# Three output projections of the first half moved into the seam ahead of the second half's attention, and the first half's routing moved between that attention's last mixes

**Trace summary.** The page is one execution under the profiler, slowest core; times in us unless marked ns, Lnnn a source line. Parts: engine busy times, 40 slices in busy tenths (PEclk is TensorE's granted clock), DMA queues, the critical chain, the costliest instruction groups (busy, mean ns, idle before and its releaser), DMA issues.

```text
span 227.9 us, 3950 instructions
## 1 busy us (share of the span) xinstructions
PE 187.4 (82%) x1476; PEld 93.7 (41%) x1476; DVE 172.3 (76%) x281; ACT 61.2 (27%) x141; POOL 45.5 (20%) x69
## 2 busy tenths in 40 slices
PE   0159566679889999999989999899987796899980
PEld 0012121122213423344555334424776345899970
DVE  0447879999998999788999985897733772888730
ACT  1000000000001629422110011669431204566640
POOL 7860000000002010000000001283000150366651
PEclk9999988999999999999999999999999599999996
DMA  6899999999999999999997705951000013220000
GB/s 176 319 405 420 423 420 421 424 420 419 419 373 419 408 411 420 415 424 402 390 358 270 275 0 171 424 228 61 6 3 0 0 48 76 74 67 26 15 25 0
DMA packets 13007, 57.28 MB, mean 251 GB/s; under 512 B 2657, under 2 KB 5379, under 8 KB 7741
## 3 DMA queue, kind: packets, MB, share of 16 engines
q1 hardware_dynamic: 10964, 54.85, 61.2%
q0 software_dynamic: 1088, 2.12, 2.7%
q10 hardware_dynamic: 936, 0.08, 0.3%
HBM read 52.47 MB, written 5.02 MB: 252 GB/s over the span
## 4 chain that ended last, share of the span: by engine, by line
PE 49%; DVE 21%; DMA 11%; issue 8%; SPq 3%; ACT 3%; POOL 2%; DVEq 0%; POOLq 0%
DVE ring L673 14%; PE bank L1013 13%; DMA ring<-in_w_main 9%; PE bank L1245 6%; PE bank L1255 5%; PE bank L1113 4%; PE bank L1177 3%; PE bank L1080 3%; PE bank L1162 2%; PE bank L1122 2%; PE bank L1144 2%; PE bank L1097 2%; PE bank L1090 2%; POOL sorted_rows L501 1%; SPq L383 1%
## 5 line engine op out<-in xcount | busy, mean ns | idle before, releaser
L1013 PE MATMUL bank<-ring,xT 128*64 128x512 f32 (+1 forms) x320 | 81.7, 642 | 25.1 <-DVE ring L673 14.4
L673 DVE TENSOR_TENSOR ring<-ring,maskt 128x2048 f32<-128x2048 f32 (+1 forms) x39 | 85.3, 2227 | 9.5 <-DMA ring<-in_w_main 9.4
L1013 PEld LDWEIGHTS bank<-ring,xT 128*64 128x64 f32 (+1 forms) x320 | 21.3, 144 | 77.0 <-DVE ring L673 34.7
L508 POOL DMA_DIRECT2D h_rows<-hraw x4 | 2.4, 605 | 117.1 <-ACT hraw L553 117.1
L519 POOL DMA_INDIRECT out_tower<-kraw,ks x15 | 17.0, 1133 | 21.0 <-DVE kraw L981 13.3
L553 ACT ACTIVATE hraw<-bank 128x512 f32<-128x512 f32 x2 | 1.2, 600 | 70.7 <-DVE stats L677 70.7
L636 ACT ACTIVATE cum<-bank,att 128x128 f32<-128x128 f32 x60 | 17.1, 369 | 9.2 <-PE bank L1245 9.1
L501 POOL DMA_INDIRECT sorted_rows<-rows,slot_i x8 | 11.6, 1452 | 32.0 <-DVE slot_i L759 30.2
L1245 PE MATMUL bank<-gl,att 128*128 128x128 f32 x120 | 16.2, 278 | 1.6 <-ACT gl L626 1.5
L1245 PEld LDWEIGHTS bank<-gl,att 128*128 128x128 f32 x120 | 14.6, 192 | 2.4 <-ACT gl L626 2.1
L1021 PE MATMUL bank<-restart,ones_bf 128*128 128x512 bf16 x53 | 14.0, 418 | 0.0
(11 more groups left out here) (158 smaller groups left out, 220.6 us busy)
## 6 DMA issues: line engine op xcount, KB each, us to landing
ring<-in_w_main SPq DMA_DIRECT2D x38, 1024.0 KB, 11.7
sorted_rows<-zero_rows SPq DMA_DIRECT2D x4, 726.0 KB, 16.3
ring<-in_w1b SPq DMA_DIRECT2D x1, 2064.0 KB, 8.1
ring<-in_w SPq DMA_DIRECT2D x1, 2048.0 KB, 13.0
maskt<-in_m_main SPq DMA_DIRECT2D x3, 512.0 KB, 13.9
xT<-in_x_t SPq DMA_DIRECT2D x1, 1248.0 KB
ring<-in_w_main SPq DMA_DIRECT2D x2, 512.0 KB
ks<-sorted_rows SPq DMA_DIRECT2D x15, 66.0 KB, 1.8
```

What stands on the lines that cost most here:

```text
L673: nc.vector.tensor_tensor(v[:, r:r + step], v[:, r:r + step], m, ALU.mult).then_inc(masked, 1)
L1013: mm = nc.tensor.matmul(sums(half)[s * B:(s + 1) * B, :], xT[0:k, t, :], v[0:k, i, s * NU:(s + 1) * NU, :], start=(t == GT - 1), stop=(t = ...
```

**Old kernel.**

- median of 3 runs: 229.31 us (228.94 to 229.6)
- the profiled execution, its own time: 229.71 us
- its span in the trace: 227.9 us
- mean granted TensorE clock: 0.969
- TensorE (PE) busy: 187.4 us, 82%
- VectorE (DVE) busy: 172.3 us, 76%
- ScalarE (ACT) busy: 61.2 us, 27%
- GpSimd (POOL) busy: 45.5 us, 20%
- chain that ended last, by engine: PE 49%, DVE 21%, DMA 11%, issue 8%

**Reference program.**

```python
W = weight * mask[None, :, :]                      # 16 x 5000 x 128
h = einsum('bg,egp->bep', x, W) + bias             # tokeniser: the 42 MB of weights are streamed

a = layernorm(h) / norm * gamma                    # attention, 8 heads of 64
q, k, v = split(a @ w_qkv + b_qkv)
a_cum = cumprod(clip(sigmoid(a @ w_a + b_a)))      # along the tokens
q, k = q * scale * a_cum, k / max(a_cum, 1e-8)
h = h + where(causal, q @ k.T, 0) @ v @ w_out + b_out

logits = layernorm(h) @ Ws + bs                    # feed-forward, one of 8 experts for each token
e = argmax(softmax(logits))
h = h + max(softmax(logits)) * (gelu(layernorm(h) @ W1[e] + b1[e]) @ W2[e] + b2[e])
```

**Change tried.** The stream keeps only the first of the four projections of the first half, ahead of its last chunk; eight chunks in a row stand behind the last mix. The other three projections follow the last chunk, in the seam, and the filler there goes from 12 matmuls to 1. VectorE adds the residual and takes its moments in the seam, where the routing stood. Transposes of the rows, logits, `choose` and `ranks` of the first half go between the mixes of the second half's attention, and `slots`, with the scatter on GpSimd, behind its last mask. The counts of the first half move from bank 2 to bank 4, its transposes from bank 1 to bank 2. ScalarE's pieces (`take_h1T`, `row_scale`, `softmax_exp`) move with them.

```diff
 PE_AHEAD = {"start": 1, "norm": 0, "gates": 2, "keys": 0, "values": 1, "first": 1, "pair0": 2, "pair1": 1, "pair2": 3,
-            "pair3": 1, "project": 5, "h1T": 3}
+            "pair3": 8}
 DVE_AHEAD = {"start": 1, "norm": 3, "clip0": 0, "scan0": 1, "clip1": 0, "scan1": 0, "first": 1, "pair0": 2,
-             "pair1": 1, "pair2": 3, "pair3": 4, "project": 0}
+             "pair1": 1, "pair2": 3, "pair3": 4}
-WARM_NORM = 12
+WARM_NORM = 1
...
# GpSimd: the scatter of the first half's rows
-                if half:
-                    spread_half(0)
...
+            spread_half(0)
             spread_half(1)
...
# ScalarE
-                if half:
-                    act.wait_ge(lg_ps, half)
                 nc.scalar.activation(xnT[:], norm_bank(half), ACT.Copy, scale=gamma_sb[:, 0:1]).then_inc(xnT_done, 1)
-                if half:
-                    softmax_exp(0)
...
                 key(0)
+                if half:
+                    row_scale(0)
                 invert(0)
...
+                    if half and hp == 1:
+                        take_h1T(0)
...
                     nc.scalar.activation(aoT[:, hp, :], bank[1], ACT.Copy).then_inc(ao_done, 1)
+                    if half and hp == 2:
+                        softmax_exp(0)
...
# VectorE
                 if half:
-                    choose(0)
-                    row_parts(0)
-                    dve.wait_ge(cnt_ps, 1)
-                    tiles_before(region)
-                    link(nc.vector.tensor_tensor(region[:], region[:], room[:], ALU.add))
-                    probability(0)
-                    slots(0)
+                    add_rows(0)          # residual, moments, var2
                 after("norm")
...
                 for hp in range(HP):
+                    if half and hp == HP - 1:
+                        choose(0)
                     mask_scores(hp)
...
-                (residual, after("project"), moments, var2 of this half, after("route"))
+                after("rest")
+                if half:
+                    row_parts(0)
+                    dve.wait_ge(cnt_ps, 1)
+                    tiles_before(region, 0)
+                    link(nc.vector.tensor_tensor(region[:], region[:], room[:], ALU.add))
+                    probability(0)
+                    slots(0)
+                    add_rows(1)
...
# TensorE
                 if half:
-                    pe.wait_ge(h1T_done, half)
+                    project(0, (1, 2, 3)).then_inc(y_ps, 1)
                     pe.wait_ge(att_done, HP)
                     keep_clock(WARM_NORM)
...
                 mm.then_inc(xnT_ps, 1)
                 if half == 0:
                     keep_clock(WARM_SEAM[2])
-                else:
-                    ranks(0)
...
                     if hp + 2 < HP:
                         key(hp + 2)
                         query(hp + 2)
+                    if half and hp == 1:
+                        pe.wait_ge(k_raw, 2 * HP)
+                        turn_rows(0)
                     if hp + 1 < HP:
                         scores(hp + 1)
                     mix(hp)
-                    if hp + 1 == HP:
-                        pe.wait_ge(wout_in, 16)
-                        project(range(HP - 1))
+                    if half and hp == 1:
+                        logits(0)
+                    if half and hp == 2:
+                        ranks(0)
                     after(f"pair{hp}")
-                project([HP - 1]).then_inc(y_ps, 1)
-                after("project")
-                (transposes of the rows)
-                after("h1T")
-                (logits)
-                after("route")
+                if half == 0:
+                    pe.wait_ge(wout_in, 16)
+                    project(0, (0,))
+                    after("rest")
+                else:
+                    project(1, range(HP)).then_inc(y_ps, 1)
+                    turn_rows(1)
+                    logits(1)
```

More of the change, by code:

```diff
@@ L332, in after @@
                 if half == 0:
-                    count = self.table[stage] if stage != "route" else 2 * NCH - n0
+                    count = self.table[stage] if stage != "rest" else 2 * NCH - n0
                     self.next = min(2 * NCH, n0 + count)
@@ L355, in logit_bank, with count_bank, h1T_bank @@
             return bank[3]
+        def count_bank(half):
+            return bank[2 if half else 4]
+        def h1T_bank(half):
+            return bank[1 if half else 2]
         def norm_bank(half):
@@ L558, in _, with take_h1T, row_scale @@
                 act.wait_ge(xnT_ps, half + 1)
-                if half:
-                    act.wait_ge(lg_ps, half)
                 nc.scalar.activation(xnT[:], norm_bank(half), ACT.Copy, scale=gamma_sb[:, 0:1]).then_inc(xnT_done, 1)
-                if half:
-                    softmax_exp(0)
+                def take_h1T(of):
+                    act.wait_ge(h1T_ps, of + 1)
+                    nc.scalar.activation(h1T[:], h1T_bank(of), ACT.Copy).then_inc(h1T_done, 1)
+                def row_scale(of):
+                    act.wait_ge(var2_done, of + 1)
+                    link(nc.scalar.activation(ln_var2[:], var2[:], ACT.Ln))
+                    nc.scalar.activation(scale2[:], ln_var2[:], ACT.Exp, scale=-0.5).then_inc(scale2_done, 1)
                 def invert(g):
@@ L613, in _ @@
                     nc.scalar.activation(aoT[:, hp, :], bank[1], ACT.Copy).then_inc(ao_done, 1)
[L614 to L618, removed]
+                    if half and hp == 2:
+                        softmax_exp(0)
+                if half:
+                    take_h1T(1)
+                    row_scale(1)
             softmax_exp(1)
@@ L738, in _, with tiles_before @@
                 mask_chunk(n)
-            def tiles_before(dst):
-                link(nc.vector.tensor_tensor(cmp[:], bank[2][:, 0:NX].rearrange("p (x a) -> p x a", a=1).broadcast_to([P, NX, NX]),
+            def tiles_before(dst, half):
+                link(nc.vector.tensor_tensor(cmp[:], count_bank(half)[:, 0:NX].rearrange("p (x a) -> p x a", a=1).broadcast_to([P, NX, NX]),
                                              steps[:].rearrange("p (a k) -> p a k", a=1).broadcast_to([P, NX, NX]), ALU.is_gt))
@@ L811, in _, with add_rows @@
                                             ALU.subtract, ALU.mult).then_inc(xn_done, 1)
-                if half:
-                    choose(0)
-                    row_parts(0)
-                    dve.wait_ge(cnt_ps, 1)
-                    tiles_before(region)
-                    link(nc.vector.tensor_tensor(region[:], region[:], room[:], ALU.add))
-                    probability(0)
-                    slots(0)
+                def add_rows(of):
+                    tiles = slice(of * NU, (of + 1) * NU)
+                    h1 = rows[:, tiles, 0:D]
+                    dve.wait_ge(res_in, 16 * (of + 1))
+                    dve.wait_ge(y_ps, of + 1)
+                    nc.vector.tensor_tensor(h1, h1, bank[2].rearrange("p (u d) -> p u d", u=NU), ALU.add)\
+                        .then_inc(h1_done, 1)
+                    dve.wait_ge(h1_done, of + 1)
+                    moments(lambda u: rows[:, of * NU + u, 0:D], stats2, mv2)
+                    nc.vector.tensor_scalar_add(var2[:], mv2[:, :, 1], LN_EPS).then_inc(var2_done, 1)
+                if half:
+                    add_rows(0)
                 after("norm")
@@ L898, in _ @@
                     after(f"pair{hp}")
[L901 to L907, removed]
-                after("project")
-                moments(lambda u: rows[:, half * NU + u, 0:D], stats2, mv2)
-                nc.vector.tensor_scalar_add(var2[:], mv2[:, :, 1], LN_EPS).then_inc(var2_done, 1)
-                after("route")
+                after("rest")
+                if half:
+                    row_parts(0)
[5 more added lines that the diff above has]
+                    add_rows(1)
             choose(1)
@@ L917, in _ @@
             dve.wait_ge(cnt_ps, 2)
-            tiles_before(first)
+            tiles_before(first, 1)
             link(nc.vector.tensor_tensor(last[:], first[:], ntile[:], ALU.add))
@@ L1048, in ranks, with project, turn_rows, logits @@
                 for t in range(t1):
-                    mm = nc.tensor.matmul(bank[2][:, 0:NX], ones_bf[:], ohb[:, t, :], start=(t == 0), stop=(t == t1 - 1))
+                    mm = nc.tensor.matmul(count_bank(half)[:, 0:NX], ones_bf[:], ohb[:, t, :], start=(t == 0), stop=(t == t1 - 1))
                 mm.then_inc(cnt_ps, 1)
+            def project(half, hps):
+                if hps[0] == 0:
+                    pe.wait_ge(k_raw, HP * (half + 1))
+                    if half:
+                        pe.wait_ge(h1T_done, half)
+                    nc.tensor.matmul(bank[2][:].rearrange("p (u d) -> p u d", u=NU), sel0[:],
+                                     bias_b[:, BO].rearrange("p (a d) -> p a d", a=1).broadcast_to([3 * NX, NU, D]),
```

(23 more changed lines are left out.)

**Predicted.** TensorE alone set the stream's end, with VectorE the limit after the change. Gain 1.85 us less cost about 1.75 gave -0.1 us; with some room for earlier last loads, 229.1 us, range 228.0 to 230.4.

**Effect.** New time over old: 0.9957, so close to no change.

The changed kernel takes 228.16 us (median, 227.04 to 229.51), the kernel before 229.24 us (228.31 to 229.97). The ratio is 0.9957, with a 95% interval of 0.9942 to 0.9972: faster by 0.99 us (0.64 to 1.33).

The account below looks back on a forecast made before the run.

Parts of the forecast that it names:

- The stream: First half's last chunks: 3.5 us of TensorE work leaves, VectorE becomes the limit, stream ends at about 136.9, 1.4 us earlier.
- The seam: Between stream and second attention's gates: three projections replace filler at no cost; the gates' 0.45 us wait for routing goes.
- The second attention: A TensorE chain that also carries transposes (0.66) and logits (1.06), ranks hidden under the eviction wait; cost about 1.75 us.
- The strongest case for slower: Second attention: expert choice ahead of the last mask delays the last mix, about 1.2 us more, 230.3 us; slower 0.23.
- The sum: Whole kernel: gain 1.85 against cost about 1.75, so -0.1 us; 229.1 us; within 0.3% given 0.45.

Follow-up runs that it names:

- eleven instructions fewer: Kernel before with 21 of the 32 filler instructions ahead of the feed-forward stage left, in the same time; 229.22 us, ratio 0.9978.
- routing's move alone: Changed kernel's routing move, but all four projections in the stream as before and 12 fillers in the seam; 229.42 us, ratio 1.0009 to the kernel before.
- projections' move alone: Changed kernel with the first half's transposes, logits, choice, ranks and slots put back in the seam; 231.98 us, ratio 1.0139 to the kernel before.
- before, fillers in the last gaps: Kernel before with five filler matmuls in the two gaps behind the second half's projection; 229.09 us, ratio 1.0015.

**Why the prediction was right in the mechanism of its stages and too cautious in its sum.**

**The main cause.** The change makes the kernel 0.99 us faster (0.64 to 1.33) by two separate things. Its stages give 0.34 us: the stream is 1.40 us shorter, the seam 0.69, the second attention 1.75 longer. The other 0.7 us come from the feed-forward stage, which the diff does not touch: TensorE's program has eleven matmul instructions fewer (twelve fillers in the seam became one), so a fetch of 16 KB of instructions no longer runs during the load of the fourth of that stage's 15 row tiles, for which VectorE and all behind it wait. Eleven tiny matmuls put back where TensorE was idle took the ratio from 0.9957 to 0.9986 (0.9967 to 1.0005), that is from -0.99 to -0.32 us, which is what the stages alone give. How the fetch delays the stage is shown in the traces of eight kernels: the load that runs beside it is marked as landed by sixteen updates, of which fifteen come together and the last 0.6 to 1.7 us late, in all eight 1.15 to 1.27 us behind the end of the fetch. Before the change that was the fourth tile's load, with its last update 1.69 us behind the others and VectorE starting 0.02 us after it; in the changed kernel's trace it is the fifth's. The size, 0.7 us, is less sure than the mechanism. The intervals of the two ratios overlap a little, only one execution of each kernel was traced, and by the traces of just these two kernels the stage differs by 0.17 us. The kernel before with eleven instructions fewer measured 0.9978 (0.9953 to 1.0003), which holds 0.7 us and nothing alike: five of its twelve executions were as short as that would make them, and seven were not.

**The stream: right, in mechanism and size.** The prediction said that 3.5 us of TensorE's work would leave the stream and only 1.4 come back, since VectorE's masks become the limit. The stream became 1.40 us shorter. That VectorE was the limit was shown by moving the one projection that stayed from between the last two of the eight chunks to ahead of all eight: TensorE did the same work, and the stream became another 1.55 us shorter, 226.21 us in all. With all four projections back in the stream TensorE was the limit again, and the stream was 0.74 us shorter than before the change, little more than the transposes that had left it.

**The seam: right in mechanism, undersized.** The prediction gave it 0.45 us, the wait of the second attention's gates (the matmuls it begins with) for the first half's routing; it measured 0.69. The missing 0.24 is seen before the change in the timeline of the seam:

```profile
139.18 2.75 PE L1021 MATMUL bank<-restart,ones_bf 128*128 128x512 bf16 x12
...
141.76 0.60 PE L1069 MATMUL bank<-ident,att 128*128 128x128 f32 x4
```

VectorE had the normalised rows ready at 141.71 us (1.11 us from 140.60), but the first half's logits (1.06) and the twelve fillers (2.75) kept TensorE until then, so all four transposes came after. In the changed kernel three of the four have begun by the time that the last rows are ready, at 141.41 us:

```profile
137.97 2.94 PE L1084 MATMUL bank<-wout_sb,aoT 128*128 128x128 f32 x24
```

It is not the number of fillers: with the routing moved but all projections in the stream and twelve fillers in the seam, so with only the logits gone from it, the seam was 4.49 us too. That also shows that the three projections cost nothing there, as forecast, though they did not end before the first rows were ready: they end at 140.91, and VectorE had the first quarter at 140.65. What sets the end is its last quarter.

**The second attention: right in mechanism, and to the digit by luck.** Forecast +1.75 us, the transposes and logits with the ranks hidden; measured +1.75. Transposes and logits take 0.58 + 0.99 = 1.57 us of the chain, and not the 0.66 + 1.06 of the forecast. Most of the other 0.18 is a matter of where the stage is taken to begin: before the change the chain counts the gates from 143.56 us, behind the last of the ranks' matmuls, while their first matmul starts at 143.42 by the timeline.

```profile
143.42 3.68 PE L1080 MATMUL bank<-xnT,wa_sb 128*128 128x512 f32 x8
```

Counted from there, the seam is 0.55 us shorter and the attention 1.61 longer, with the same sum. The strongest case for slower, that the choice of experts would hold back the last mix, did not come about, by a margin of 0.1 us: the score mask behind the choice ended at 169.08 us, and the mix at 169.22 waited for the eviction that ended at 169.18.

**The sum: the step that failed.** Taking the stages as the whole, the prediction came to -0.1 us and 229.1, with a time within 0.3% of before as the likeliest case. Corrected for the seam they give -0.34. It had no term for the feed-forward stage, whose instructions and their order are the same; the 0.7 us there made of a change within 0.3% one of 0.43%. That the measured time still lay in the range from 228.0 to 230.4 owes to the range's width and not to a term of the sum.

**What the parts are worth alone.** The routing's move alone measured 1.0009 of before (0.9993 to 1.0024), the projections' move alone 1.0139 (1.0114 to 1.0164), both 0.9957. With the projections late, the routing would stand whole between the stream's end and the gates (8.45 us and not 5.18), and TensorE, idle meanwhile, then ran the gates at 1.2 GHz for another 1.7 us. So in this order of work the gain in the stream is only to be had if the routing leaves the seam.

**What looked like a cause and was none.** The routing of the second half is 0.53 us shorter in the trace after, since the logits took 1.60 us before, at a granted clock of 0.5, and 1.07 after. Two other kernels whose program is that of the kernel before but for fillers took 1.07 as well, and one of them, with fillers in the gaps ahead of the logits, measured 1.0015 (0.9994 to 1.0037). The 0.53 us belongs to the one execution that was traced. The granted clock fell to half (1.2 GHz) 0.35 us after the logits began there, at 176.23 us, and 2.37 us after they began in the kernel with eleven instructions fewer, whose program is the same up to that point. The Trainium skill says, in "TensorE: Matmul & The Clock Gate", Part 1, of the point at which the clock rises that it varies by 500 ns either way from run to run. These traces show it of the fall, and by 2.0 us.

One account lies within the interval of every kernel. It adds up the stream, the seam and the second attention by the traces, and takes off 0.71 us (the difference of the two groups of traces in the feed-forward part) where the fetch comes behind the fourth load. Against the measured change (us):

| kernel | by the account | measured |
|---|---|---|
| changed | -1.05 | -0.99 (-1.33 to -0.64) |
| changed, first projection early | -2.62 | -2.84 (-3.32 to -2.36) |
| routing's move alone | +0.40 | +0.21 (-0.16 to +0.55) |
| projections' move alone | +2.85 | +3.18 (+2.61 to +3.76) |
| before, fillers in the last gaps | +0.01 | +0.34 (-0.14 to +0.85) |
| changed, eleven instructions more | -0.33 | -0.32 (-0.76 to +0.11) |
| before, eleven instructions fewer | -0.72 | -0.50 (-1.08 to +0.07) |

Without the 0.71 the first two rows would be -0.34 and -1.91, outside their intervals; the projections' move alone (+3.56) and eleven instructions fewer (-0.01) would stay inside, so the term rests on the first two and on the eleven instructions put back.

What stays open: which engine's instructions the packet holds was not shown. That its place follows TensorE's count of instructions, and that VectorE's, ScalarE's and GpSimd's counts are the same in all eight kernels, speaks for TensorE. Open too is how often the fetch meets a given load in executions that were not traced, and so how much of the 0.7 us another kernel would see.

**What to carry to other kernels.**

When work leaves the engine that limits a stage, find the next engine's pace before counting the gain, and then put what work remains where the first engine idles: here one projection moved from the end of the stream to its start was worth more than the whole change. Two moves that are each worth nothing, or less, can pay together when one clears the way for the other. Where a change of under half a per cent is to be explained, compare stages from a common point and not spans, and ask of every unexplained stage whether a second trace of the same program shows it too.

**What the runs showed of the hardware that was not expected.**

- A fetch of instructions can delay another engine's load. A packet of 16 KB took 0.88 to 1.19 us on the DMA engines, and a load of 66 KB that ran at the same time had one of its sixteen semaphore updates 0.6 to 1.7 us behind the other fifteen, and 1.15 to 1.27 us behind the end of the packet in all eight traces; the reader waits for that one. Eleven instructions of TensorE more or fewer moved that packet by 1.7 us (on the changed kernel) and 1.4 us (on the kernel before). The Trainium skill tells, in "Runtime: NRT & Kernel Launch", Instruction fetch mechanics, that an engine's instructions are refilled in blocks of 16 KiB through a DMA queue, "mostly hidden"; the packets of 16,384 bytes agree with the block, but from the load beside it the fetch was not hidden. The DMA page ("DMA: Bandwidth & Descriptors", Queues, rings and completion order) of the Trainium skill says that each DMA engine takes turns between its queues by whole packets. One late update of sixteen agrees with one DMA engine whose share of the load stood behind the long packet; the records do not name the DMA engine.
- Idle time on TensorE was paid for twice when the routing stood whole in the seam: 3.3 us of waiting, and 1.7 us more for the gates just behind it. The granted clock was 1.00 up to 146 us, while TensorE idled and just after, and 0.52 (1.2 GHz for nearly all of it) from 146 to 149.
